# Attention logits on Trainium2: plain logits 1.5 steps ahead in one block of 16 matmuls, one transpose of the maxima, a first step written out

## The chip, the cores and the metric

One core of a Trainium2 chip runs the whole kernel; the other seven idle. The metric is the time of one execution on the device in microseconds, as the median of several runs. PE is TensorE, DVE is VectorE, ACT is ScalarE, POOL is GpSimd, and SP (SyncE) only issues DMAs here.

## What is computed

One transformer block over 16 batches of 128 tokens with 256 features: cross attention with 32 heads of 8 dimensions and rotary positions, then a mixture of eight experts of hidden width 256, every expert computed for every token. All in float32.

```python
def _L0_xattn_ref(x, ctx, pos_map, ctx_pos_map, Wq, Wkv, Wout, bout):
    q = (x @ Wq).reshape(b, n, N_HEADS, HEAD_DIM)
    k, v = jnp.split(ctx @ Wkv, 2, axis=-1)
    ...
    q = apply_axial_rope(q, pos_map)
    k = apply_axial_rope(k, ctx_pos_map)
    logits = jnp.einsum('bqhd,bkhd->bhqk', q, k) * scale
    w = jax.nn.softmax(logits, axis=-1)
    attn = jnp.einsum('bhqk,bkhd->bqhd', w, v)
    ...
    return attn @ Wout + bout
...
x = x + jnp.tanh(g_xattn[0]) * _L0_xattn_ref(_layernorm(x, axis=-1), ctx_1024, ...)
x = x + jnp.tanh(g_ffn[0]) * _L0_ffn_ref(_layernorm(x, axis=-1), ...)
```

## The kernel before

Every engine has its own program, written out by hand in the order in which it issues; semaphores tie them together. Nothing is scheduled by a planner, and each engine works strictly through its list. Attention runs in 16 steps, one a batch, and the experts follow. In step i three batches are in work: f = i + 1 has its plain logits made, b = i its transposed logits, exponentials and products with V, and t = i - 1 its division, output projection and residual.

**Two kinds of logits.** The softmax needs each row's maximum before the exponential. `logits(b, k)` (L1331) makes the plain logits of eight heads: eight matmuls of 31 rows into the two PSUM banks LM. `row_max(b, k)` (L961, DVE) reduces them to 16-bit maxima in MX. `transpose_m` (L1344, PE) transposes the maxima, `m_evac` (L662, ACT) copies them to MT, and `spread_max` (L313, SP) puts them by DMA into the 32nd row of each group of QT; the matching row of KT holds -1. `logits_t(b, k)` (L1357, PE) then makes the transposed logits with 32 rows, so that the maximum is already subtracted, into the two banks LT, and `exps` (L669, ACT) reads them. `attend` (L1373, PE) multiplies by V and by ones. Each batch has four blocks k = 0 to 3 of eight heads (32 heads lie in four groups of 32 partitions, the row tiles): blocks 0 and 1 use row tiles 0 and 1, blocks 2 and 3 use tiles 2 and 3. LM and LT have one buffer each: the logits of a block wait for the maximum of the block before (`max_done`), the transposed logits for the exponential before (`exp_done`).

**The maxima in halves.** After blocks 0 and 1 of a batch, and again after 2 and 3, 16 rows of maxima are transposed, copied and sent: two matmuls, two copies and two DMAs a batch.

**Q and K.** They are made for two batches at once (a pair, m). `transpose_h`, `hT_high` (L640), `hT_low` (L943) and `project_q` make Q in odd steps, `project_k` makes K in even steps (both through `product`, L1247, three matmuls a term since float32 is split into a high and a low part). `rope` (L953, L956, DVE) and `rotate` (L369, L372, POOL) turn them, `high16` (L646, ACT) and `low16` (L379, POOL) split them into two 16-bit parts, and six DMAs of SP (`spread_q` L296, `spread_k` L307) put them on the row tiles. These wait until the last transposed logits of the pair two before are done.

**Other work in the steps.** `project_v` (PE) and `v_evac` (L654); `transpose_o`, `divide` (L969, L973), `transpose_a`, `a_high` (L683), `a_low` (L980), `project_o`; `residual` (L985) with the statistics of the second layernorm (L992, L998); `norm2` on POOL; and in six of the steps a third of an expert's weights is split into its high part (ACT, L737) and low part (`low_third`, POOL, L430). `low16(2, ...)` is the third pair's.

**The start.** Before step 0 come loads, sines, the 8 rotary tables (`tables`, L1275, `table`, L632), the layernorm of x (`stats1_in` L863, `guess1_of`, `rstd1_of`, `shift1`, `norm1` L626), Q and K of the first pairs, and all four blocks of plain logits of batch 0 with block 0 of batch 1. After step 15 the router's weights are worked out on POOL, DVE and ACT while PE begins with the experts, and from about 227 us on PE runs without a stop.

## Time and profile before

| | us |
|---|---|
| median of 3 runs (469.19 to 473.37) | 472.34 |
| the profiled execution's own time | 475.17 |
| its span, first to last instruction | 473.4 |
| PE busy (modelled ends) | 440.7 |
| VectorE busy | 299.5 |
| ScalarE busy | 216.6 |
| GpSimd busy | 206.8 |

The profile comes from one execution. A share over the whole span mixes three stages: the start (to about 47 us), attention (to about 193) and the experts, in which PE is the only busy engine. So the stages are read apart, by windows of time, and within a stage by the waits that end last. In the timeline the instructions of a line that follow each other closely are merged.

### The profile page before, as it was taken

The numbers are of one execution on the slowest core, as the hardware profiler recorded it, in microseconds if no ns is written. First come the engines' busy times: TensorE is split into PE (matmuls) and PEld (weight loads), VectorE is DVE, ScalarE is ACT, GpSimd is POOL, SyncE is SP. The second block draws the span as 40 slices with busy tenths as digits, with TensorE's granted clock in tenths as the row PEclk, the third lists the DMA queues.
The fourth block names the chain that finished last, engine by engine and source line by source line (L and its number), as shares of the span: only waits on it lengthen the run. The fifth ranks groups of instructions, "written<-read, shape, count | busy, mean of one in ns | idle before, by whom it ended". The sixth has DMA issues, their size and how long they took to land.

```text
span 473.4 us, 11325 instructions
## 1 busy us (share of the span) xinstructions
PE 440.7 (93%) x4376; PEld 361.4 (76%) x4376; DVE 299.5 (63%) x567; ACT 216.6 (46%) x375; POOL 206.8 (44%) x226
## 2 busy tenths in 40 slices
PE   1775899999999999998999999999999999999997
PEld 0664676777776666776889888888988888898886
DVE  6847669999999987345656545464544546464555
ACT  3534658778777776482523232223223222322321
POOL 5552748867767645196435051070070280360000
PEclk9978669999999999999999999999999999999999
DMA  7164111211201220003001002001010000000022
GB/s 190 46 193 157 47 35 38 69 35 40 70 15 60 70 70 3 2 9 124 3 1 66 1 0 68 0 1 66 1 53 13 0 0 0 1 1 0 1 88 91
DMA packets 18452, 20.48 MB, mean 43 GB/s; under 512 B 5096, under 2 KB 17128, under 8 KB 18408
## 3 DMA queue, kind: packets, MB, share of 16 engines
q1 hardware_dynamic: 15912, 19.45, 12.4%
q10 hardware_dynamic: 2496, 0.41, 0.5%
q8 instruction: 32, 0.52, 0.4%
q14 instruction: 12, 0.10, 0.1%
HBM read 11.30 MB, written 2.10 MB: 28 GB/s over the span
## 4 chain that ended last, share of the span: by engine, by line
PE 75%; DVE 13%; issue 5%; POOL 4%; DMA 1%; SPq 1%; ACT 0%; DVEq 0%; POOLq 0%
PE PS L1247 61%; DVE MX L961 6%; PE PS L1373 4%; PE PS L1331 3%; PE PS L1357 2%; PE PS L1275 1%; DMA ID<-in_ident 1%; DVE X L985 1%; PE PS L1390 1%; DVE ST L992 1%; DVE SM L953 1%; DVE SM L956 1%; PE PS L1260 1%; PE PS L1384 1%; POOL H L423 1%
## 5 line engine op out<-in xcount | busy, mean ns | idle before, releaser
L1139 DVE TENSOR_TENSOR SM<-SM,PS 128x512 f32<-128x512 f32 x64 | 43.8, 687 | 107.0 <-PE PS L1247 65.5
L801 ACT ACTIVATE SM<-PS 128x512 f32<-128x512 f32 x64 | 38.2, 599 | 140.5 <-PE PS L1247 140.5
L1247 PE MATMUL PS<-H2H,WH 128*128 128x512 f32 x256 | 100.5, 392 | 0.0
L1247 PE MATMUL PS<-H2L,WH 128*128 128x512 f32 x256 | 100.0, 391 | 0.0
L1247 PE MATMUL PS<-H2H,WL 128*128 128x512 f32 x256 | 99.9, 390 | 0.0
L961 DVE TENSOR_REDUCE MX<-PS 128x8 f16<-128x1024 f32 x64 | 77.6, 1213 | 22.7 <-PE PS L1331 22.6
L669 ACT ACTIVATE E<-PS 128x1024 f32<-128x1024 f32 x64 | 65.5, 1023 | 31.4 <-PE PS L1357 30.2
L1247 PE MATMUL PS<-WH,MH 128*128 128x256 f32 x256 | 71.7, 280 | 0.7 <-DVE LG L1017 0.7
L1247 PE MATMUL PS<-WL,MH 128*128 128x256 f32 x256 | 71.6, 280 | 0.0
L1247 PE MATMUL PS<-WH,ML 128*128 128x256 f32 x256 | 71.4, 279 | 0.0
L448 POOL TENSOR_SCALAR WH<-WS 128x512 fp32r<-128x512 f32 x18 | 26.8, 1491 | 70.3 <-PE PS L1247 69.7
L1247 PEld LDWEIGHTS PS<-H2H,WL 128*128 128x128 f32 x256 | 48.1, 188 | 10.3
L1165 DVE SCALAR_TENSOR_TENSOR X<-PS,WT,X 128x256 f32<-128x256 f32 x128 | 53.5, 476 | 3.6 <-POOL WT L573 2.1
L1247 PEld LDWEIGHTS PS<-H2H,WH 128*128 128x128 f32 x256 | 48.1, 188 | 9.7 <-issue 0.5
L1247 PEld LDWEIGHTS PS<-H2L,WH 128*128 128x128 f32 x256 | 48.1, 188 | 8.8
L808 ACT ACTIVATE MH<-SM 128x512 fp32r<-128x512 f32 x64 | 40.0, 629 | 29.8 <-DVE SM L1139 29.8
L1247 PEld LDWEIGHTS PS<-WH,MH 128*128 128x128 f32 x256 | 48.1, 188 | 2.6 <-DVE LG L1017 1.1
L1247 PEld LDWEIGHTS PS<-WL,MH 128*128 128x128 f32 x256 | 48.1, 188 | 1.3
L1247 PEld LDWEIGHTS PS<-WH,ML 128*128 128x128 f32 x256 | 48.1, 188 | 0.0
L1145 DVE TENSOR_TENSOR ML<-SM,MH 128x512 fp32r<-128x512 f32 x64 | 44.2, 696 | 4.7 <-ACT MH L808 3.3
L1373 PE MATMUL PS<-E,VA 128*32 128x128 f32 x1024 | 43.5, 290 | 0.0
L1373 PEld LDWEIGHTS PS<-E,VA 128*32 128x32 f32 x1024 | 25.3, 113 | 7.4 <-issue 2.6
(169 smaller groups left out, 698.7 us busy)
## 6 DMA issues: line engine op xcount, KB each, us to landing
WS<-in_Wexp SPq DMA_DIRECT2D x8, 768.0 KB, 4.5
QK<-Q SPq DMA_DIRECT2D x24, 128.0 KB, 2.1
QK<-K SPq DMA_DIRECT2D x21, 128.0 KB, 2.1
out<-X SPq DMA_DIRECT2D x8, 256.0 KB, 2.2
X<-in_x SPq DMA_DIRECT2D x3, 512.0 KB, 6.1
CTX<-in_ctxT SPq DMA_DIRECT2D x1, 768.0 KB, 5.2
X<-in_x SPq DMA_DIRECT2D x2, 256.0 KB, 4.0
QK<-MT SPq DMA_DIRECT2D x32, 4.0 KB
```

Of the source, the lines that this page charges most:

```text
L448: nc.gpsimd.tensor_scalar(WH[:, slot, c], WS[:, slot, c], 1.0, None, ALU.mult).then_inc(wh_done, 1)
L669: nc.scalar.activation(E[:, k % 2, :], LT.rearrange("p a n -> p (a n)"), ACT.Exp, scale=SCALE).then_inc(exp_done, 1)
L801: nc.scalar.activation(SIL[:, c, :], PS[:, c, :], ACT.Silu).then_inc(silu_done, 1)
L808: nc.scalar.activation(MH[:, par, c, :], MID[:, c, :], ACT.Copy).then_inc(mh_done, 1)
L961: nc.vector.tensor_reduce(MX[:, b % 2, half, :, 4 * part:4 * (part + 1)], LM.rearrange("p j (u n) -> p j u n", u=4), AX_X, ALU.max).then_i ...
L1139: nc.vector.tensor_tensor(MID[:, c, :], SIL[:, c, :], PS[:, 2 + c, :], ALU.mult).then_inc(m_done, 1)
L1145: nc.vector.tensor_tensor(ML[:, par, c, :], MID[:, c, :], MH[:, par, c, :].bitcast(F32), ALU.subtract).then_inc(ml_done, 1)
L1165: nc.vector.scalar_tensor_tensor(X[:, tile, :], o, WT[:, tile, bass.ds(e, 1)], X[:, tile, :], ALU.mult, ALU.add).then_inc(acc_done, 1)
L1247: last = mm(dst, s, m, start=n == 0, stop=n == len(ops) - 1)
L1331: last = mm(LM[:, j, cols], QT[(rows, *at)], KT[(rows, *at)], start=True, stop=True)
L1357: last = mm(LT[:, j, cols], KT[(rows, *at)], QT[(rows, *at)], start=True, stop=True)
L1373: last = mm(OBANK[32 * c:32 * (c + 1), P * k:P * (k + 1)], VA[:, b % 2, 4 * k + c, 32 * s:32 * (s + 1)], E[:, k % 2, P * (4 * s + c):P * ( ...
```

## The change

The row positions of the maxima, the arithmetic and the amount of work stay the same; what moves is when it is issued, and what it waits for.

- Plain logits are two blocks further ahead of the transposed ones than the same block: `block(b, k)` issues the transposed logits of (b, k) and the plain ones of block 4(b+1) + k + 2, alternately, 16 matmuls in one run, after both waits. Before, the plain ones were of 4(b+1) + k + 1, in a group behind. The two kinds are now always on different pairs of row tiles. `row_max` moves by one block in DVE's list accordingly.
- One `transpose_m` of 32 rows a batch, behind block 2, with one `m_evac` and one `spread_max`.
- `project_v` is early in the step, `attend(b, 2)` ahead of the second half of `project_q`.
- The first step is written out by hand on PE, ACT and POOL, and the start is ordered anew on all engines: 10 row maxima are made there instead of 5 (9 with the old step 0), K of pair 2 is made in the start, half of Q's low weights on POOL, the loads of late inputs ahead of the spreads, and the first `transpose_h` waits for its own identity alone (`d_id`), since the two identities have a semaphore each.

SP and POOL, then ACT's first step, DVE's start, and PE:

```diff
-            def spread_max(b, half):
-                sp.wait_ge(mT_sb, 2 * b + half + 1)
-                sp.dma_start(QT[ROWS * (2 * half + 1) - 1:ROWS * (2 * half + 2):ROWS, (b // 2) % 2, :, toks(b)],
-                             MT[:, half, :]).then_inc(m_dma[half], 16)
+            def spread_max(b):
+                sp.wait_ge(mT_sb, b + 1)
+                sp.dma_start(QT[ROWS - 1:P:ROWS, (b // 2) % 2, :, toks(b)], MT[:]).then_inc(m_dma, 16)
             def load_low_rank():
...
             spread_q(0)
-            load_x(3)
-            load_ctx(2)
-            sp.dma_start(BOUT[:], bout.partition_broadcast(P)).then_inc(d_late, 16)
-            sp.dma_start(TRI[:], lower_tri).then_inc(d_late, 16)
-            sp.dma_start(RW[:], Wr.rearrange("(k p) e -> p k e", p=P)).then_inc(d_late, 16)
-            load_x(4)
-            step(-1)
+            spread_k(1)
+            spread_q(1)
+            spread_max(0)
             for e in range(2):
                 sp.dma_start(WS[:, e, :], Wexp[EXPERT[e]]).then_inc(d_ws[e], 16)
             for i in range(B):
...
+            def first_step():
+                rotate(pool, nc.gpsimd, 2, KW, KR, k_terms, k_turn, k_rot)
+                rstd1_of(3)
+                low_third(0, 0)
+                low16(pool, nc.gpsimd, 2, KR, K16, k_hi, k_lo, k_dma)
+                pool.wait_ge(wo_hi, 1)
+                nc.gpsimd.tensor_tensor(PWL[:, 2, :], PW[:, 2, :], PWH[:, 2, :].bitcast(F32),
+                                        ALU.subtract).then_inc(wo_lo, 1)
+                pool.wait_ge(tanh_done, 1)
+                nc.gpsimd.tensor_scalar(TGB[:], BOUT[:], TG2[:, 0:1], None, ALU.mult).then_inc(tgb_done, 1)
+                pool.wait_ge(tgb_done, 1)
+                add_bias(0)
...
+            def first_step():
+                norm1(4)
+                norm1(5)
+                exps(0, 0)
+                exps(0, 1)
+                v_evac(1)
+                hT_high(2)
+                exps(0, 2)
+                m_evac(1)
+                act.wait_ge(d_pw[2], 16)
+                nc.scalar.activation(PWH[:, 2, :], PW[:, 2, :], ACT.Copy).then_inc(wo_hi, 1)
+                high16(2, KR, K16, k_rot, k_hi, k_dma)
+                exps(0, 3)
+                norm1(6)
+                norm1(7)
+                split_third(0)
...
             clear_v()
-            stats1_in((0, 1))
+            stats1_in(0)
             guess1_of(0)
             find_angles(True)
             shift1(0)
             find_angles(False)
             spread_trig()
-            q_weights(0)
+            stats1_in(1)
+            guess1_of(1)
             hT_low(0)
             q_weights(1)
-            stats1_in((2, 3))
-            guess1_of(1)
+            shift1(1)
+            stats1_in(2)
+            guess1_of(2)
             rope(0, KBANK[0], k_ps, KR, KW, k_lo, k_terms)
-            shift1(1)
             rope(0, HBANK, q_ps, QR, QW, q_lo, q_terms)
             rotate(dve, nc.vector, 0, QW, QR, q_terms, q_turn, q_rot)
-            stats1_in((4, 5))
+            hT_low(1)
             low16(dve, nc.vector, 0, QR, Q16, q_hi, q_lo, q_dma)
-            guess1_of(2)
-            hT_low(1)
             rope(1, KBANK[1], k_ps, KR, KW, k_lo, k_terms)
-            shift1(2)
+            rope(1, HBANK, q_ps, QR, QW, q_lo, q_terms)
+            stats1_in(3)
             row_max(0, 0)
             row_max(0, 1)
-            rope(1, HBANK, q_ps, QR, QW, q_lo, q_terms)
             row_max(0, 2)
-            stats1_in((6, 7, 8, 9))
+            stats1_in(4)
             row_max(0, 3)
-            stats1_in((10, 11, 12, 13, 14, 15))
+            shift1(2)
+            row_max(1, 0)
+            rope(2, KBANK[2], k_ps, KR, KW, k_lo, k_terms)
+            row_max(1, 1)
+            stats1_in(5)
+            stats1_in(6)
+            stats1_in(7)
             guess1_of(3)
-            row_max(1, 0)
+            row_max(1, 2)
             hT_low(2)
+            row_max(1, 3)
             shift1(3)
+            row_max(2, 0)
             rope(2, HBANK, q_ps, QR, QW, q_lo, q_terms)
-            for i in range(B):
+            row_max(2, 1)
...
+            def both_logits(b, k, f, kf):
+                logits_t_waits(b, k)
+                logits_waits(f, kf)
+                for n, (head_t, head) in enumerate(zip(heads(b, k), heads(f, kf))):
+                    last_t = logit_t(*head_t)
+                    last = logit(*head)
+                    if n == 7:
+                        last_t.then_inc(p2_ps, 1)
+                        last.then_inc(p1_ps, 1)
+            def block(b, k):
+                n = BLOCKS * (b + 1) + k + 2
+                if n < BLOCKS * B:
+                    both_logits(b, k, *divmod(n, BLOCKS))
+                else:
+                    logits_t(b, k)
+            def transpose_m(b):
+                pe.wait_ge(max_done, BLOCKS * (b + 1))
+                pe.wait_ge(v_done, b + 1)
+                if not b:
+                    pe.wait_ge(d_id16, 16)
+                nc.tensor.transpose(TB16[0:HEADS, 0:P], MX[:, b % 2].rearrange("p a j u -> p (a j u)"),
+                                    ID16[:]).then_inc(mT_ps, 1)
             def attend(b, k):
...
             def step(i):
                 f, b, t = i + 1, i, i - 1
                 final = i == B - 1
-                logits_t(b, 0)
-                if live(f):
-                    logits(f, 1)
+                block(b, 0)
                 if live(t):
                     attend(t, 3)
+                if live(f):
+                    project_v(f)
                 if q_pair(i) is not None:
                     transpose_h(q_pair(i))
                 if h2_pair(i) is not None:
                     transpose_h2(h2_pair(i))
                 if final:
                     router_logits(0)
-                logits_t(b, 1)
-                if live(f):
-                    transpose_m(f, 0)
-                    logits(f, 2)
+                block(b, 1)
                 if live(t):
                     transpose_o(t)
                 attend(b, 0)
                 if final:
                     router_transpose(0)
                     router_logits(1)
-                logits_t(b, 2)
+                block(b, 2)
                 if live(f):
-                    logits(f, 3)
+                    transpose_m(f)
                 attend(b, 1)
                 if live(t):
                     transpose_a(t)
-                if live(f):
-                    project_v(f)
                 if q_pair(i) is not None:
                     project_q(q_pair(i), 0)
                 if k_pair(i) is not None:
...
                 if final:
                     router_transpose(1)
                     router_logits(2)
-                logits_t(b, 3)
-                if live(f + 1):
-                    logits(f + 1, 0)
-                if live(f):
-                    transpose_m(f, 1)
+                block(b, 3)
+                attend(b, 2)
                 if q_pair(i) is not None:
                     project_q(q_pair(i), 1)
-                attend(b, 2)
                 if live(t):
                     project_o(t)
                 if final:
                     router_transpose(2)
                     transpose_h2(PAIRS - 2)
+            def first_step():
+                block(0, 0)
+                transpose_h(2)
+                block(0, 1)
+                attend(0, 0)
+                project_v(1)
+                block(0, 2)
+                transpose_m(1)
+                attend(0, 1)
+                project_q(2, 0)
+                block(0, 3)
+                attend(0, 2)
+                project_q(2, 1)
             transpose_h(0)
             tables(0)
...
             logits(0, 0)
             tables(4)
             logits(0, 1)
-            transpose_h(2)
...
```

Where the steps meet, PE's list reads as follows. This is the end of step 1 and the beginning of step 2 before (L1331 plain logits, L1357 transposed, L1344 transpose of maxima, L1373 `attend`, L1247 projections):

```order
L1344 MATMUL PS<-ID,MX 16x128 [waits v_done,max_done]
L1247 MATMUL PS<-HTH,PWH 128x256 [waits hT_lo]
...
L1373 MATMUL PS<-E,VA 32x128 [waits exp_done]
L1373 MATMUL PS<-E,VA 32x128 x7
L1247 MATMUL PS<-PWH,ATH 128x256 [waits wo_lo,a_lo]
...
L1357 MATMUL PS<-QK 128x128 [waits exp_done,m_dma0]
L1357 MATMUL PS<-QK 128x128 x7
L1331 MATMUL PS<-QK 128x128 [waits max_done]
L1331 MATMUL PS<-QK 128x128 x7
```

And now, the same border of steps 1 and 2 from `attend(1, 2)` on (L1388 plain logits, L1392 transposed, L1449 `attend`, L1290 projections):

```order
L1449 MATMUL PS<-E,VA 32x128 [waits exp_done]
L1449 MATMUL PS<-E,VA 32x128 x7
L1290 MATMUL PS<-HTH,PWH 128x256 [waits hT_lo]
...
L1290 MATMUL PS<-PWH,ATH 128x256 [waits wo_lo,a_lo]
...
L1392 MATMUL PS<-QK 128x128 [waits max_done,exp_done,m_dma]
L1388 MATMUL PS<-QK 128x128
L1392 MATMUL PS<-QK 128x128
L1388 MATMUL PS<-QK 128x128
```

The transpose is gone from this place, the two kinds of logits alternate, and the first of them waits for exponential, maximum and DMA at once.

VectorE's list in the start, before (L961 maxima, L953 and L956 `rope`, L863 statistics, L943 `hT_low`), from the first row maximum to the last ahead of step 0:

```order
L961 TENSOR_REDUCE MX<-PS 128x2x4 [waits p1_ps] x2
L953 TENSOR_TENSOR SM<-PS,TABLES 128x512 [waits q_lo,tab_sb,q_ps]
L956 STREAM_SHUFFLE SM<-PS 128x512
L961 TENSOR_REDUCE MX<-PS 128x2x4 [waits p1_ps]
...
L961 TENSOR_REDUCE MX<-PS 128x2x4 [waits p1_ps]
L943 TENSOR_TENSOR HTL<-PS,HTH 128x512 [waits q_ps,hT_hi]
L878 SCALAR_TENSOR_TENSOR NB<-MV,RS 128x10 [waits rstd1]
```

Now, from the maximum (1,0) on (L996 maxima, L988 and L991 `rope`, L978 `hT_low`):

```order
L996 TENSOR_REDUCE MX<-PS 128x2x4 [waits p1_ps]
L988 TENSOR_TENSOR SM<-PS,TABLES 128x512 [waits k_lo,tab_sb,k_ps]
L991 STREAM_SHUFFLE SM<-PS 128x512
L996 TENSOR_REDUCE MX<-PS 128x2x4 [waits p1_ps]
...
L996 TENSOR_REDUCE MX<-PS 128x2x4 [waits p1_ps]
L978 TENSOR_TENSOR HTL<-PS,HTH 128x512 [waits q_ps,hT_hi]
L996 TENSOR_REDUCE MX<-PS 128x2x4 [waits p1_ps]
L913 SCALAR_TENSOR_TENSOR NB<-MV,RS 128x10 [waits rstd1]
L996 TENSOR_REDUCE MX<-PS 128x2x4 [waits p1_ps]
```

K's `rope` of pair 2 stands between the maxima (1,0) and (1,1), and `hT_low` has two maxima behind it before Q's `rope`.

GpSimd's list around the first step, now (L369 and L372 `rotate`, L408 layernorm, L430 `low_third`, L379 `low16`):

```order
L369 TENSOR_TENSOR SM<-SM,TABLES 128x512 [waits k_terms]
L372 TENSOR_TENSOR SM<-SM 128x512 [waits k_turn]
L408 TENSOR_TENSOR RS<-NW,NHALF 128x10 [waits guess1]
L430 TENSOR_TENSOR WL<-WS,WH 128x512 [waits wh_done]
L379 TENSOR_TENSOR K<-SM,K 128x512 [waits k_dma,k_hi]
L501 TENSOR_TENSOR PWL<-PW,PWH 128x512 [waits wo_hi]
L504 TENSOR_SCALAR TGB<-BOUT,TG 128x256 [waits tanh_done]
L402 TENSOR_TENSOR X<-X,TGB 128x256 [waits tgb_done,h_ready]
L369 TENSOR_TENSOR SM<-SM,TABLES 128x512 [waits q_terms]
```

The third of the expert's weights (L430) stands ahead of K's low part; before, it stood behind the rest of Wout, TGB, the bias and Q's low part, at the end of the step.

## Rows read from the trace of the kernel before

**Rows 1.** The page's 40 slices: busy tenths of VectorE.
```profile
DVE  6847669999999987345656545464544546464555
```

**Rows 2.** Windows, two steps: busy us and instructions of each engine, PEclk, DMA, GB/s.
```profile
116.60:134.90 18.30, 18.01 (x322) 13.39 (x320) 17.07 (x29) 14.44 (x26) 13.45 (x16) 1.00 0.15 47
```

**Rows 3.** Waits of VectorE, 80 to 160 us: total, times, longest.
```profile
DVE MX L961 <- PE PS L1331: 4.1, 12, 0.6
```

**Rows 4.** Timeline, steps' border: start, duration, engine, line, form, [idle before <-releaser].
```profile
121.89 0.22 PE L1344 MATMUL PS<-ID,MX 128*16 128x128 f16 x1
...
122.00 1.22 DVE L961 TENSOR_REDUCE MX<-PS 128x8 f16<-128x1024 f32 x1 [0.17 <-PE PS L1331]
...
122.04 0.39 PE L1247 MATMUL PS<-HTH,PWH 128*128 128x256 f32 x1
...
124.43 0.39 PE L1357 MATMUL PS<-QK 32*128 32x128 f16 x8
...
124.67 0.39 PE L1331 MATMUL PS<-QK 31*128 31x128 f16 x8
...
125.10 1.23 DVE L961 TENSOR_REDUCE MX<-PS 128x8 f16<-128x1024 f32 x1 [0.60 <-PE PS L1331]
```

**Rows 5.** Windows, the stretch with half the granted clock.
```profile
50.00:67.06 17.06, 16.59 (x194) 12.10 (x198) 9.25 (x13) 9.53 (x16) 9.61 (x10) 0.50 0.01 3
```

**Rows 6.** Timeline of the start, ScalarE and PE.
```profile
6.91 1.08 ACT L626 ACTIVATE H<-X,NB,RS 128x256 f32<-128x256 f32 x2
...
10.59 1.09 PE L1260 MATMUL PS<-ID,H 128*128 128x128 f32 x4 [10.59 <-DMA ID<-in_ident]
```

**Rows 7.** Timeline of VectorE, first 73 us.
```profile
27.45 1.23 DVE L961 TENSOR_REDUCE MX<-PS 128x8 f16<-128x1024 f32 x1 [3.11 <-PE PS L1331]
...
45.98 0.69 DVE L953 TENSOR_TENSOR SM<-PS,TABLES 128x512 f32<-128x512 f32 x1 [2.44 <-PE PS L1247]
...
54.86 1.23 DVE L961 TENSOR_REDUCE MX<-PS 128x8 f16<-128x1024 f32 x1 [2.64 <-PE PS L1331]
...
57.23 1.21 DVE L961 TENSOR_REDUCE MX<-PS 128x8 f16<-128x1024 f32 x1
...
72.68 1.19 DVE L961 TENSOR_REDUCE MX<-PS 128x8 f16<-128x1024 f32 x1
```

**Rows 8.** Timeline of PE, two blocks that ran interleaved, full and half clock.
```profile
76.26 0.23 PE L1357 MATMUL PS<-QK 32*128 32x128 f16 x2
...
76.47 0.22 PE L1331 MATMUL PS<-QK 31*128 31x128 f16 x2
...
54.12 0.29 PE L1357 MATMUL PS<-QK 32*128 32x128 f16 x2
...
54.44 0.31 PE L1331 MATMUL PS<-QK 31*128 31x128 f16 x2
```

**Rows 9.** Timeline: an exponential, and a maximum with the logits behind it.
```profile
116.92 1.02 ACT L669 ACTIVATE E<-PS 128x1024 f32<-128x1024 f32 x1 [0.29 <-PE PS L1357]
...
127.31 1.19 DVE L961 TENSOR_REDUCE MX<-PS 128x8 f16<-128x1024 f32 x1
...
128.56 0.40 PE L1331 MATMUL PS<-QK 31*128 31x128 f16 x8
```

**Rows 10.** SP's queue, and K's spreads from 60 to 160 us: issue to landing.
```profile
121.94 1.87 SPq L296 DMA_DIRECT2D QK<-Q  x3
...
DMA to landing us min/median/max: 2.0/2.1/2.7
```

**Rows 11.** Timeline of VectorE, step 13.
```profile
166.46 1.22 DVE L961 TENSOR_REDUCE MX<-PS 128x8 f16<-128x1024 f32 x1 [0.25 <-PE PS L1331]
168.52 1.22 DVE L961 TENSOR_REDUCE MX<-PS 128x8 f16<-128x1024 f32 x1 [0.83 <-PE PS L1331]
```

**Rows 12.** Timeline of GpSimd, first step.
```profile
50.64 1.27 POOL L495 TENSOR_TENSOR PWL<-PW,PWH 128x512 fp32r<-128x512 f32 x1
...
53.00 0.74 POOL L402 TENSOR_TENSOR X<-X,TGB 128x256 f32<-128x256 f32 x1 [0.17 <-POOL TGB L498]
```

225 lines of the change are left out of this document (117 added, 108 removed).

## Prediction

> **What bounds the kernel now.** I read the page's slices first [rows 1]: VectorE is at nine tenths or more from the seventh to the fourteenth slice (71 to 166 us), where attention runs. So I asked the windows for one pair of steps [rows 2]: in 18.30 us VectorE works 17.07, TensorE 18.01 with modelled ends but its weight loads only 13.39, ScalarE 14.44, GpSimd 13.45. So the steady part is VectorE's, and what is to be had there is its idle time: the waits between 80 and 160 us come to 4.1 us, all of them row maxima waiting for plain logits [rows 3]. The timeline shows where: a maximum sits 0.17 us idle behind `a_low` (L980), the next 0.60 us idle behind the rotary terms [rows 4]. In the second case PE was busy all along: `transpose_m` at 121.89, two projections and `attend` from 122.04, `logits_t` at 124.43, the plain logits at 124.67, ending 125.06, and the maximum at 125.10.
>
> Two other stretches are not VectorE's. From 50.00 to 67.06 us the granted clock is 0.50 (the 1.2 GHz level) and PE is the bound, VectorE busy 9.25 of 17.06 [rows 5]. Before that both wait in turns for a serial start: PE's first work waits for an identity until 10.59 [rows 6], VectorE is idle 2.44 us for the projection of pair 2 and 2.64 us for the logits of (2,0) [rows 7]. (f,k) is block k of batch f. After 183 us no row maximum is left in either version; the rest hangs on the end of step 15 and moves with it.
>
> **The packed block.** Now eight matmuls of one kind on two row tiles take 0.39 to 0.40 us, and the other eight start 0.24 later [rows 4]. No 16 written alternately exist before, but PE ran them so where both waits were over: all 16 from 76.26 to 76.69, the last two starting by 76.47 [rows 8]. At the half level the same took 54.12 to 54.75. So I take 0.43 us for 16 (0.63 at half), against 0.63 for two groups in sequence (124.43 to 125.06): 0.2 us of PE saved a block, about 0.4 at half, less in the one block of four that overlaps already. Bounds: 0.4 and 0.63.
>
> From 76.26 to 76.47 the rows start eight groups of two matmuls, so one starts every 14 ns [rows 8]. The Trainium skill (TensorE: Matmul & The Clock Gate, "Wait — 56ns, not 53.3ns?") puts the least start-to-start time at about 25 ns for any matmul; 16 of them would then take 0.40 us of starts, and no block could end sooner than two groups in turn do. The rows disagree, and decide.
>
> **Steady steps.** The count of maxima and the other work of VectorE are unchanged; only their waits change. The least time from the end of one maximum to the start of the next is 0.06 to the first matmul (128.50 to 128.56), 0.40 for eight [rows 9], 0.04 to the reader (125.06 to 125.10) [rows 4]: 0.5. A block of 16 makes it 0.53. Maxima with nothing or only `a_low` (0.41, of which 0.08 overlaps) between them therefore keep a wait of about 0.18, in both steps of a pair. Behind the rotary terms the wait was 0.60 because PE needed 2.4 us from 122.04 to 124.43 and then both groups in turn [rows 4]. The same projections and `attend` stay, but 0.24 of `logits_t` in front of the logits is gone, 0.15 of `transpose_m`, and one change between matmuls of 128 and of 32 rows, about 0.1. Ahead of the even step's wait `project_v` is gone (three matmuls, now early in the step). So 0.60 becomes about 0.1. The idle time of 1.02 a pair (0.17, 0.60 and 0.25 in the even step) becomes 0.45: **0.6 us a pair**. From the maxima at 72.68 to the end of step 11 these are 4.5 pairs: **2.7 us**.
>
> Added waits: each block now waits for the exponential and the maximum before it. Behind it in PE's queue stand `attend` and the projections. An exponential takes 1.02 [rows 9], starts as the block ends, and has 1.2 us of maximum running beside it, so VectorE's wait ends last and the join costs nothing; without that cover an ordinary exponential would add at most what `a_high` and `high16` in front of it on ScalarE take. The maxima's one transpose is followed by one DMA where two were; it leaves half a step before its use.
>
> The spreads of Q and K of a pair are now needed one block earlier. SP issues three of Q in 1.87 us after the last `logits_t` of the pair before, then three of K, which land 2.0 to 2.7 us after issue [rows 10]. That is 1.87 + 1.25 + 2.1 = 5.2 us, at worst 5.9. Their reader is the third block of the next step: 2.4 (maximum and rotary terms) + 3.5 (into the next step) = 5.9 us after the same point. Hidden, with 0.7 to spare.
>
> **Last steps (12 to 14).** There is no rope, and a maximum is idle 0.83 us at 168.52, its start 2.06 behind the one before [rows 11]. Two starts can now be 1.22 + 0.49 = 1.71 apart, or 1.69 by PE's queue: 0.4 saved a step, for two steps. In step 14 one maximum of three is gone (it was made in the start) and the exponentials take over: I give it 1.0, between 0.4 and 1.7. Together **1.8 us**.
>
> **The start.** (1) The first transposes wait for ID alone. The input of `transpose_h(0)`, two ACTIVATEs, ends at 7.99 [rows 6], so they start at 8.1, not 10.59. The tables behind them wait for the sines, so of 2.5 us I keep 1.9 for K's rope; with `hT_low(1)` and `rope(1)` moved forward, the first maximum starts at 24.5 where it was 27.45 [rows 7]: 3.0 earlier. (2) From (0,0) to (2,1) there are nine intervals. Each is at least 1.71: 15.4. Between them stand two short statistics 0.75, six statistics with the aggregates 2.75, `hT_low(2)` 0.6, the ropes of K and Q 1.35 each: 6.8, of which 0.45 at five places lies in the turn, so 4.6. New waits: `hT_low(2)` stands behind `attend`, `project_v(1)`, the ScalarE copies of V and HTH, 2.5 us after its maximum; `rope(2)` of Q waits 1.8 for `project_q(2,1)`. That is 24.3 us, so (2,1) starts at 48.8. I assume the half-level clock comes here again, for about as long; PE's parts of the two waits double, 1.8 us: 50.6 against 57.23, **6.6 earlier**. (3) From (2,1) to (3,2) the trace has 57.23 to 72.68, 15.45, mostly at the half level [rows 5, 7]. By the steady parts it is 1.7 + 6.4 + 2.4 = 10.5. A new wait comes in: GpSimd makes `low_third(0, 0)` ahead of `low16` of K, and ScalarE's half of it only comes after the last exponential of the first step. With it six pieces of about 1.27 us (`low_third`, low16 of K, the Wout rest, the two of Q's rotation, low16 of Q) and three of 0.74 to 0.9 (TGB, two biases) follow each other, 9.9 us [rows 12], and `rope(3)` waits for the last: 1.1 late. With 1.4 for the half level: 13.0, **2.4 less**. If the half level stays away altogether, (3,2) comes 12.7 earlier than now; if it lasts 7 us more, 6.
>
> **Sum.** 6.6 + 2.4 + 2.7 + 1.8 = 13.5. The profiled span of 473.4 becomes 459.9, and its run of 475.17 becomes 461.7. The median of the runs shown, 472.34, lies 2.8 below that run: **459.0**.
>
> **Rivals.**
> - *Only a part of the start comes through.* The first step's waits are larger: `hT_low(2)` and the GpSimd line behind `low_third`, at the half level. For it: VectorE lost 2.44 and 2.64 there before [rows 7]. If the start gives 4.5, half of 9, the sum is 9.0 or less, and the last part may halve: 463.5 to 467.5. Chance 0.20.
> - *The start's gain is taken back.* The first half of attention is limited by ScalarE or GpSimd, whatever VectorE does. Against it: 14.44 and 13.45 of 18.30 [rows 2]. Only the packing would stay, 2.7 + 1.8 less the 0.4 of step 14 and more: 469. Chance 0.08.
> - *The 16 don't pack.* They then take 0.63, as two groups in turn do [rows 4]. Two turns a pair have no other work beside them and each loses 0.2: 0.4 a pair, 2.7 us with the last steps, 461.7. Against it stand both blocks of rows 8. Chance 0.03, part of the forecast's range below. The 25 ns of the Trainium skill (same page and section) would lead here.
> - *Slower: the spreads arrive late.* If the K spreads land over 2.8 us after issue, each pair's third block waits for them, and VectorE with it. To undo 13.5 us over six pairs the delay must be 2.25 beyond that, 5.05 from issue; to end 5 slower, 5.9. K's longest is 2.7 [rows 10]. It would give about 477. Chance 0.04.
> - *Forecast as worked out*, 455 to 463.5: 0.63; better, the half level staying away, 453 to 455, or below: 0.05.
>
> **The numbers.** The forecast and its better side hold 0.68. The range 453 to 467.5 takes in the first rival as well and leaves out the 0.08, the 0.04 and 0.03 below it. About 1% (4.7 us) is what a measurement of this kernel can tell from no change. Below 467.6: 0.88; within: 0.08; above 477: 0.04.
>
> **What would show it.** The 16 interleaved matmuls in 0.43 us; the idle time of maxima from 80 to 160 us at 2 us or less instead of 4.1; the tenth maximum ending near 50 to 52 us; the third block of step 2 with no wait for a DMA; a maximum every 1.7 us in steps 12 to 13; attention's last `residual` 13 us earlier, and the stretch behind it as long as now. A steady pair still at 18.2 us, or PE at the half level beyond the time saved, would make it wrong.

## The result, and the profile after

The changed kernel took 469.04 us, median of 20 runs (465.95 to 471.46), beside 472.36 us for the kernel before on the same chip (20 runs, 468.90 to 474.92): a ratio of 0.9933, 95% interval 0.9910 to 0.9955. That is 3.3 us faster, where 13.3 were forecast (the forecast's 13.5 from the profile's run, rounded on the way to 459.0; 472.34 less 13.5 is 458.8). Ratios leave out one run of all below, 480.73 us of `e4_before_packed`, which was slow, over 1.5% above the fastest of its kernel. The profiled execution took 468.43 us, with a span of 466.6 us: 6.8 less than the span of before.

The page's slices of VectorE and the granted clock after; the first answers to [rows 1]:

```profile
DVE  7985499999999694337565454644546455464545
...
PEclk9995699999999899999999999999999999999999
```

VectorE is at nine tenths earlier, but the fourteenth digit of the clock now shows a short dip near 160 us too. Here are windows of two steps, and of the half-level stretch (1.2 GHz) in the start, answering to [rows 2] and [rows 5]. From 24.0 to 33.4 us, ahead of that stretch, PE was busy 7.36 of 9.40 us at the full level.

```profile
114.00:132.00 18.00, 15.98 (x314) 11.81 (x314) 16.97 (x30) 13.83 (x24) 13.34 (x15) 1.00 0.15 47
...
33.40:50.40 17.00, 10.48 (x132) 7.51 (x132) 8.21 (x24) 7.53 (x12) 4.50 (x3) 0.50 0.23 89
```

PE's work in a pair fell from 18.01 to 15.98 us, and yet the pair only from 18.25 to 18.00. VectorE's waits from 80 to 160 us, answering to [rows 3]:

```profile
DVE MX L996 <- PE PS L1388: 3.9, 9, 1.1
DVE SM L988 <- PE PS L1290: 0.9, 4, 0.2
DVE ATL L1015 <- ACT ATH L703: 0.4, 2, 0.2
```

The maxima wait 3.9 us, where 4.1 stood before and 2 or less was forecast. But the changed kernel is about 8 us ahead here, and from 150 us on the window holds a part of step 12, which it did not before. From 70 to 150 us, nearly the same steps as before's 80 to 160:

```profile
DVE MX L996 <- PE PS L1388: 2.5, 9, 0.3
DVE SM L988 <- PE PS L1290: 0.9, 4, 0.2
DVE ATL L1015 <- ACT ATH L703: 0.2, 1, 0.2
```

So the maxima's waits fell by 1.6 us, and a new one of 0.9 came in that the forecast did not have: four times the rope waits for Q's projection. VectorE in the start, answering to [rows 7]: the first maximum, (1,2), `hT_low(2)`, the rope of Q of pair 2, (2,1), and (3,2).

```profile
23.78 1.22 DVE L996 TENSOR_REDUCE MX<-PS 128x8 f16<-128x1024 f32 x1 [0.32 <-PE PS L1388]
...
37.31 1.22 DVE L996 TENSOR_REDUCE MX<-PS 128x8 f16<-128x1024 f32 x1
42.18 0.69 DVE L978 TENSOR_TENSOR HTL<-PS,HTH 128x512 fp32r<-128x512 f32 x1 [3.65 <-ACT HTH L660]
...
50.59 0.69 DVE L988 TENSOR_TENSOR SM<-PS,TABLES 128x512 f32<-128x512 f32 x1 [4.53 <-PE PS L1290]
...
51.83 1.21 DVE L996 TENSOR_REDUCE MX<-PS 128x8 f16<-128x1024 f32 x1
...
63.77 1.21 DVE L996 TENSOR_REDUCE MX<-PS 128x8 f16<-128x1024 f32 x1
```

Maximum against maximum, the start looks as forecast: (3,2) at 63.77 instead of 72.68, 8.9 earlier (9.0 forecast). But this comparison flatters the change. Each maximum now stands one block earlier in its step than the maximum of the same number did, so it comes early against all the work around it. The exponential E of a block has the same place in both kernels, so from here on the ledger goes by the starts of the exponentials: (3,0), (12,0) and (15,3), first before, then after.

```profile
78.79 1.00 ACT L669 ACTIVATE E<-PS 128x1024 f32<-128x1024 f32 x1
...
159.79 1.02 ACT L669 ACTIVATE E<-PS 128x1024 f32<-128x1024 f32 x1 [0.51 <-PE PS L1357]
...
191.68 1.03 ACT L669 ACTIVATE E<-PS 128x1024 f32<-128x1024 f32 x1 [1.33 <-PE PS L1357]
```

```profile
71.80 1.01 ACT L689 ACTIVATE E<-PS 128x1024 f32<-128x1024 f32 x1
...
151.98 1.03 ACT L689 ACTIVATE E<-PS 128x1024 f32<-128x1024 f32 x1 [0.96 <-PE PS L1392]
...
184.92 1.03 ACT L689 ACTIVATE E<-PS 128x1024 f32<-128x1024 f32 x1 [1.33 <-PE PS L1392]
```

So the gain is 7.0 us at (3,0), 7.8 at (12,0) and 6.8 at (15,3); (14,0), at 176.16 before and 170.51 after, is 5.7 earlier. Steps 12 and 13 give back 2.2, and step 14 gains 1.1. In step 12 PE waits for a transfer (waits of PE from 150 to 175 us; SP's queue; the time to landing of K's copies over the whole run, answering to [rows 10]):

```profile
PE PS L1392 <- DMA QK<-K: 2.3, 1, 2.3
...
152.00 1.84 SPq L314 DMA_DIRECT2D QK<-K  x3
...
DMA to landing us min/median/max: 2.0/2.1/4.0
```

The block of 16, one turn between two maxima (the last matmul of the block is the row of 114.35; answering to [rows 4, 8, 9]):

```profile
112.80 1.21 DVE L996 TENSOR_REDUCE MX<-PS 128x8 f16<-128x1024 f32 x1
...
114.16 0.21 PE L1392 MATMUL PS<-QK 32*128 32x128 f16 x1 [0.25 <-DVE MX L996]
...
114.35 0.21 PE L1388 MATMUL PS<-QK 31*128 31x128 f16 x1
...
114.60 1.03 ACT L689 ACTIVATE E<-PS 128x1024 f32<-128x1024 f32 x1 [0.49 <-PE PS L1392]
114.64 1.22 DVE L996 TENSOR_REDUCE MX<-PS 128x8 f16<-128x1024 f32 x1 [0.29 <-PE PS L1388]
```

The 16 take 0.40 us from 114.16 to 114.56 (0.43 forecast), but they start 0.15 behind the maximum's end at 114.01, not 0.06, and the turn is 0.63 us, not 0.53.

### The profile page after: what moved, and what is told of

Same layout as the page of the kernel before. It is cut to its first block, busy times and chain, and to the rows that moved or that the text cites. A ratio compares the mean times of both kernels' runs of the same rounds, so it can differ in the third digit from the quotient of the medians.

```text
span 466.6 us, 11258 instructions
## 1 busy us (share of the span) xinstructions
PE 422.7 (91%) x4360; PEld 346.9 (74%) x4360; DVE 299.9 (64%) x565; ACT 211.7 (45%) x359; POOL 207.9 (45%) x228
## 4 chain that ended last, share of the span: by engine, by line
PE 64%; DVE 21%; issue 7%; POOL 5%; DMA 1%; ACT 1%; SPq 1%; DVEq 0%; POOLq 0%; ACTq 0%
PE PS L1290 57%; DVE MX L996 9%; PE PS L1449 3%; PE PS L1392 2%; DVE SM L988 2%; DVE ST L1027 1%; DVE SM L991 1%; DVE X L1020 1%; DVE HTL L978 1%; DVE ST L898 1%; PE PS L1388 1%; DMA QK<-K 1%; DVE RSUM L1004 1%; DMA QK<-Q 1%; DVE AT L1008 1%
## 5 line engine op out<-in xcount | busy, mean ns | idle before, releaser
L1290 PE MATMUL PS<-H2H,WH 128*128 128x512 f32 x256 | 100.5, 393 | 0.0
L1290 PE MATMUL PS<-H2L,WH 128*128 128x512 f32 x256 | 100.0, 391 | 0.0
L1290 PE MATMUL PS<-H2H,WL 128*128 128x512 f32 x256 | 99.9, 390 | 0.0
L996 DVE TENSOR_REDUCE MX<-PS 128x8 f16<-128x1024 f32 x64 | 77.6, 1212 | 12.1 <-PE PS L1388 12.0
L1290 PE MATMUL PS<-WH,MH 128*128 128x256 f32 x256 | 71.7, 280 | 0.6 <-DVE LG L1052 0.6
L1290 PE MATMUL PS<-WL,MH 128*128 128x256 f32 x256 | 71.6, 280 | 0.0
L1290 PE MATMUL PS<-WH,ML 128*128 128x256 f32 x256 | 71.4, 279 | 0.0
L1290 PEld LDWEIGHTS PS<-H2H,WL 128*128 128x128 f32 x256 | 48.1, 188 | 10.3
L1290 PEld LDWEIGHTS PS<-H2H,WH 128*128 128x128 f32 x256 | 48.1, 188 | 9.7 <-issue 0.5
L1290 PEld LDWEIGHTS PS<-H2L,WH 128*128 128x128 f32 x256 | 48.1, 188 | 8.7
L1290 PEld LDWEIGHTS PS<-WH,MH 128*128 128x128 f32 x256 | 48.1, 188 | 2.5 <-DVE LG L1052 1.1
L1392 PE MATMUL PS<-QK 32*128 32x128 f16 x512 | 27.2, 223 | 25.1 <-DVE MX L996 22.6
L1290 PEld LDWEIGHTS PS<-WL,MH 128*128 128x128 f32 x256 | 48.1, 188 | 1.3
L1290 PEld LDWEIGHTS PS<-WH,ML 128*128 128x128 f32 x256 | 48.1, 188 | 0.0
L1392 PEld LDWEIGHTS PS<-QK 32*128 32x128 f16 x512 | 16.7, 95 | 38.6 <-issue 22.9
```

What stands on the lines that cost most here:

```text
L996: nc.vector.tensor_reduce(MX[:, b % 2, half, :, 4 * part:4 * (part + 1)], LM.rearrange("p j (u n) -> p j u n", u=4), AX_X, ALU.max).then_i ...
L1290: last = mm(dst, s, m, start=n == 0, stop=n == len(ops) - 1)
L1392: return mm(LT[:, j, cols], KT[(rows, *at)], QT[(rows, *at)], start=True, stop=True)
```

## The experiments

There are fifteen runs below, in four groups (e1 to e4), each group on a chip of its own; those of a group share their runs of the kernel before. "Clock" is the median over the runs of the mean granted clock; "pair" is half the time from the exponential (6,0) to (10,0) in the profile; "step 12" is (12,0) to (13,0). Ratios are to the kernel before of the same group, and only they compare kernels of different groups. They are not the quotients of the medians; the two differ by up to 0.25%. "At an equal clock" compares the lines of time against clock through the runs of two kernels, read at 0.974.

| kernel | runs | median us | ratio (95%) | clock | pair | step 12 |
|---|---|---|---|---|---|---|
| before, all four groups | 88 | 471.36 | | 0.978 | 18.25 | 8.49 |
| changed, first study | 20 | 469.04 | 0.9933 (0.9910 to 0.9955) | 0.974 | 18.00 | 10.67 |
| e1_after_again | 12 | 469.43 | 0.9940 (0.9909 to 0.9970) | 0.972 | 18.00 | 10.62 |
| e1_wait_order | 10 | 467.50 | 0.9901 (0.9866 to 0.9936) | 0.975 | 17.82 | 9.72 |
| e1_hT_early | 6 | 465.64 | 0.9892 (0.9855 to 0.9929) | 0.973 | 18.02 | 10.45 |
| e1_k_on_scalar | 10 | 466.99 | 0.9915 (0.9883 to 0.9946) | 0.976 | 18.00 | 8.33 |
| e2_two_groups | 6 | 465.81 | 0.9866 (0.9821 to 0.9911) | 0.976 | 17.77 | 8.25 |
| e2_filler | 12 | 470.28 | 0.9969 (0.9937 to 1.0000) | 0.973 | 18.00 | 10.73 |
| e2_three_mends | 6 | 462.04 | 0.9790 (0.9743 to 0.9838) | 0.983 | 17.81 | 8.21 |
| e2_id_joined | 12 | 469.44 | 0.9949 (0.9919 to 0.9979) | 0.978 | 18.02 | 8.92 |
| e3_groups_mends | 6 | 461.82 | 0.9795 (0.9747 to 0.9844) | 0.980 | 17.77 | 8.25 |
| e3_mixed | 6 | 462.65 | 0.9814 (0.9770 to 0.9859) | 0.978 | 17.77 | 8.25 |
| e3_mixed_q | 6 | 462.65 | 0.9815 (0.9770 to 0.9859) | 0.981 | 17.88 | 8.26 |
| e3_before_id | 12 | 469.80 | 0.9973 (0.9942 to 1.0004) | 0.978 | 18.25 | 8.49 |
| e4_before_again | 12 | 471.75 | 0.9988 (0.9948 to 1.0027) | 0.976 | 18.25 | 8.49 |
| e4_before_packed | 12 | 475.78 | 1.0056 (1.0028 to 1.0084) | 0.978 | 18.70 | 8.55 |
| e4_mixed_q_first | 6 | 461.53 | 0.9769 (0.9723 to 0.9816) | 0.980 | 17.77 | 9.58 |

### The changed kernel and the kernel before once more

> The changed kernel once more, on the same chip as the three that follow, to compare them with. Between 466 and 471 us. The theory that the length of the half-level clock decides how one run differs from the next expects the runs with a lower mean granted clock to be the longer ones, about 2.6 us for each 0.01 of the mean clock, as the 20 runs so far have it (0.981 with 465.95 us, 0.962 with 471.46 us).

It came to 469.43 us, and the slope again to about 2.3 us for 0.01 of the clock. For the kernel before it is 3.1 over its 88 runs (0.01 is about 9.4 us more at the half level).

> The kernel before once more. Theory A (the profile of the forecast had an unusually long half-level stretch, 50 to 67 us): another profile has under 24 us at the half level, its exponential (2,0) comes 2 to 5 us earlier than 70.2 us, and from there to the exponential (15,3) it takes the same 121.4 us within 0.3. Rival: the start is the same within 1 us, and the 2.8 us between that run and the median lie elsewhere.

Theory A holds. The new profile of before has (2,0) at 67.58 instead of 70.24, and (3,0) here:

```profile
67.58 1.02 ACT L669 ACTIVATE E<-PS 128x1024 f32<-128x1024 f32 x1 [0.80 <-PE PS L1357]
...
76.14 1.00 ACT L669 ACTIVATE E<-PS 128x1024 f32<-128x1024 f32 x1
```

From (2,0) to (15,3) both profiles of before take 121.43 or 121.44 us. All their difference lies in the start. The same kernel reached (3,0) 2.65 us apart, with 27 us at the half level ahead of it in one profile (of a run 2.8 over the median shown) and 24 in the other. The changed kernel's two profiles differ likewise: (3,0) at 71.80 with 20.5 us at the half level ahead of it, and at 74.88 with 24. So the first profile of each sets a slow start against a quick one, and gives a start gain of 7.0 us. The second profiles have 24 us at the half level each, and give 1.3 (3.2 by the maxima (3,2), at 70.02 and 66.84). From (3,0) to (12,0) both pairs give 0.8.

### The turn of 0.63 us

> Theory A (the turn from one maximum to the next is 0.63 us instead of 0.53 because the block's wait for the maximum is an instruction of its own, with a second waiting instruction behind it): with the wait for the exponential first and the wait for the maximum on the first weight load, the first matmul starts 0.06 us after the maximum's end instead of 0.15. Exposed turns are about two a step, so the steady pair goes from 17.99 to about 17.7 us and the whole is 1.5 to 2.5 us shorter. Rival (PE needs 0.15 us from any semaphore to the first of 16 interleaved matmuls, since the weights of four row tiles have to be loaded): nothing changes, 0.15 us stays, and the time is within 0.5 us of the changed kernel's.

```diff
             def both_logits(b, k, f, kf):
-                logits_t_waits(b, k)
                 logits_waits(f, kf)
+                logits_t_waits(b, k)
```

Two maxima of this kernel in the same place of the step:

```profile
115.44 1.22 DVE L996 TENSOR_REDUCE MX<-PS 128x8 f16<-128x1024 f32 x1
...
117.19 1.23 DVE L996 TENSOR_REDUCE MX<-PS 128x8 f16<-128x1024 f32 x1 [0.21 <-PE PS L1388]
```

The turn is 117.19 − 116.66 = 0.53 us, and elsewhere the first matmul starts 0.06 behind the maximum's end (114.20 to 114.26): theory A on the turn. The pair gains 0.18, somewhat less than expected. The median is 1.9 lower, 1.0 of it at an equal clock. The changed kernel's list has the maximum's wait first of three ("waits max_done,exp_done,m_dma"). That this one is an instruction of its own, with the exponential's on the weight load behind it, is a reading of that list: the trace does not show such an instruction, only what the order costs.

### Is packing worth anything?

> The same order of work as the changed kernel, but each block runs its transposed logits as one group of eight on two row tiles and the plain ones behind as a second, with the waits of each ahead of it. Theory A (the packing is worth 0.2 us a block, the eight matmuls of the second group starting 0.24 us later): the turn between two maxima goes from 0.63 to about 0.78 us, a steady pair from 18.0 to about 18.4 us, and the whole is 2.5 to 4 us longer than the changed kernel. Rival (VectorE's work fills a pair whatever PE does): the pair stays at 18.0 to 18.1 us and the whole within 1 us.

```diff
-                    both_logits(b, k, *divmod(n, BLOCKS))
+                    logits_t(b, k)
+                    logits(*divmod(n, BLOCKS))
```

Both theories are wrong in sign: written as two groups the kernel is *faster* than the changed one, 3.5 us by the ratios (0.9866 against 0.9940, whose intervals only just part), and the pair is 0.23 shorter. Rows of one block show a part of it:

```profile
112.90 1.19 DVE L996 TENSOR_REDUCE MX<-PS 128x8 f16<-128x1024 f32 x1
...
113.58 0.40 PE L1392 MATMUL PS<-QK 32*128 32x128 f16 x8
...
114.02 1.02 ACT L689 ACTIVATE E<-PS 128x1024 f32<-128x1024 f32 x1 [0.18 <-PE PS L1392]
...
114.14 0.39 PE L1388 MATMUL PS<-QK 31*128 31x128 f16 x8 [0.17 <-DVE MX L996]
```

The transposed logits wait for an exponential that is long done. They run at 113.58, while the maximum still does (to 114.09), and only the plain eight are left for the turn: first start 0.05 behind the maximum, 0.39 for eight. The exponential starts at 114.02, before the maximum's end; in the packed block it starts 0.59 after it (114.60 against 114.01). So the packed block takes the transposed logits, and the exponential and `attend` behind them, out of the maximum's shadow and saves nothing in the turn.

But this edit also takes away the second wait ahead of the block, and most of the 0.23 us is that: with the packed block kept and only the two waits exchanged (`e1_wait_order`) the pair is 17.82, against 17.77 here. Holding the transposed logits back is thus worth 0.05 us a pair. With the other mends the two forms come out alike too (`e2_three_mends` 0.9790, `e3_groups_mends` 0.9795).

Nor is the packing lost in the two groups. Where both waits are over, PE runs them interleaved though they are written one behind the other, all 16 from 109.69 to 110.11:

```profile
109.69 0.23 PE L1392 MATMUL PS<-QK 32*128 32x128 f16 x2
109.71 0.23 PE L1388 MATMUL PS<-QK 31*128 31x128 f16 x2
...
109.86 0.22 PE L1392 MATMUL PS<-QK 32*128 32x128 f16 x2
109.89 0.22 PE L1388 MATMUL PS<-QK 31*128 31x128 f16 x2
```

The two kinds stand on different pairs of row tiles here, as in the changed kernel.

> The kernel before with one part of the change: in three of the four blocks of a step the transposed and the plain logits run as one block of 16 that waits for the exponential and the maximum before it; no lead, no other move. Theory A (the transposed logits could run while the maximum still does, and holding them back puts 0.1 to 0.2 us and the work behind them later): a steady pair, 18.25 us in maxima before, is 0.1 to 0.4 us longer, and the whole 1 to 3 us longer. The forecast's view (0.2 us of PE saved a block): a pair 0.3 to 0.4 us shorter and the whole 2 to 3 us shorter.

```diff
-                logits_t(b, 2)
                 if live(f):
-                    logits(f, 3)
+                    both(b, 2, f, 3)
```

(likewise for blocks 0 and 3). The time goes the way of theory A: the pair is 0.45 us longer, the median 3.9 above before's 471.89, and the ratio gives 2.6 (1.3 to 4.0). The waits of VectorE from 80 to 160 us are 5.9 instead of the 4.1 of [rows 3]:

```profile
DVE MX L961 <- PE PS L1349: 5.9, 12, 0.6
```

But this is not the changed kernel's block. In the old order blocks 0 and 2 have their plain logits on the *same* two row tiles as their transposed ones, and there alternate writing packs nothing: the 16 of such a block start over 0.41 us and take 0.63, as two groups in turn do.

```profile
105.47 0.23 PE L1348 MATMUL PS<-QK 32*128 32x128 f16 x2
...
105.88 0.22 PE L1349 MATMUL PS<-QK 31*128 31x128 f16 x2
```

Its waits are also in the order that costs 0.15 us. So the 0.45 holds three things: the held-back logits, 0.63 instead of 0.40 behind the maximum, and the order of the waits. It is no measure of the packing. What the runs do separate is this: the new order of work as two groups makes a pair of 18.25 into 17.77; joined blocks with the waits exchanged 17.82; joined blocks as in the changed kernel 18.00.

### The wait for the spread of K

> The three copies of K into the row groups for pair 7 are issued from ScalarE's queue, two behind the exponential (11,3) and one behind (12,0), instead of from SyncE's behind the three of Q. Theory A (the third block of step 12 waits 2.3 us because the last copy of K is issued at 153.2 and lands 4 us later): the last copy is issued near 153 but beside those of Q, and lands by 155.5; the wait for a transfer in step 12 goes from 2.3 to under 0.5 us, and the whole is 1.5 to 2 us shorter. Rival (what is late is the transfers, six of 128 KB, and not their issue): the last lands near 157 all the same, the wait stays at about 2 us, and so does the time.

```diff
+                if i == B - 5:
+                    spread_k(PAIRS - 1, ((0, 0), (2, 0)))
...
+                if i == B - 4:
+                    spread_k(PAIRS - 1, ((1, 1),))
```

(the first behind `exps(11, 3)`, the second behind `exps(12, 0)`; SP leaves out its own for that pair). Waits of PE from 150 to 175 us:

```profile
PE PS L1397 <- DMA QK<-K: 0.9, 1, 0.9
```

The wait fell from 2.3 to 0.9, and step 12 from 10.67 to 8.33. But the longest landing is still 3.8 us: theory A on what the issue costs, and the rival is right that the transfers themselves run longer here. The two are not separated further. That the transfers run longer for this pair could be read in before's trace: [rows 10] ends at 160 us, and K's last spreads are issued from 160.3 to 162.3 there, with these times to landing:

```profile
DMA to landing us min/median/max: 2.5/2.8/3.4
```

The median is 2.4 lower, but only 0.7 at an equal clock, and step 12 says why. `e2_id_joined` waits for K as well, yet has no half-level stretch there:

```profile
PE PS L1393 <- DMA QK<-K: 1.8, 1, 1.8
```

Its step 12 takes 8.92 us. So the wait itself costs about 0.6 us against the 8.33 here. `e1_after_again`, with a wait of 2.0 us and 3.4 us at the half level, takes 10.62: the other 1.7 come with the half level. Whether the wait brings that stretch on is not shown, but the profiles lean that way: of the six with a wait of 1.8 us or more, five have a half-level stretch in or at step 12, of the seven with 1.0 or less only one. In `e2_two_groups`, where only the plain eight wait for K, the wait was 0.8 without any of this.

### The first step

> ScalarE copies HTH of pair 2 behind the exponential (0,0) instead of behind (0,1) and the copy of V. Theory A (the queue of ScalarE is what makes VectorE wait 3.7 us for it): hT_low(2) no longer waits that long, the maximum (3,2) comes up to 3 us earlier than 63.8 us, and the whole is 2 to 3 us shorter. Rival (the half-level clock makes PE the bound of the first step, so that the wait only moves to the rope of Q of pair 2, which waits 4.5 us for its projection now): that wait grows by what the other loses, (3,2) stays within 0.5 us of 63.8, and the time is the same.

```diff
                 exps(0, 0)
+                hT_high(2)
                 exps(0, 1)
                 v_evac(1)
-                hT_high(2)
```

Theory A on the wait. VectorE in the first step (`hT_low(2)`, maxima, the rope of Q of pair 2):

```profile
42.06 0.68 DVE L978 TENSOR_TENSOR HTL<-PS,HTH 128x512 fp32r<-128x512 f32 x1
...
45.48 1.23 DVE L996 TENSOR_REDUCE MX<-PS 128x8 f16<-128x1024 f32 x1 [1.20 <-PE PS L1388]
50.18 0.69 DVE L988 TENSOR_TENSOR SM<-PS,TABLES 128x512 f32<-128x512 f32 x1 [3.48 <-PE PS L1290]
```

The wait of 3.65 is gone, the next grew by less than 1, and the rope's fell from 4.53 to 3.48. From the exponential (0,0) to (2,0) it took 24.7 us against 28.4 in `e1_after_again` and 28.2 in the first profile. The maximum (3,2) came at 63.92, where the rival had it, but the 63.8 it was to be compared with had 20.5 us at the half level ahead of it; `e1_after_again`, with 24 us as here, has 66.84. The median is 3.8 lower (3.2 at an equal clock, 2.3 by the ratios, whose intervals overlap).

> The first transposes wait for both identities again. Theory A (the start's chain goes over these transposes, as the forecast had it with 1.9 us): the first maximum comes 1.5 to 2.5 us later than 23.8 us, and the whole is 1.5 to 2.5 us longer than the changed kernel. Rival (the start is bound by the sines and the tables, the identity only happened to be waited for): the first maximum comes less than 0.5 us later and the time is the same.

The first transposes started at 10.34 instead of 7.78, and the first maximum at 26.2, where the changed kernel has 23.8 and 24.5. So the chain does go over them. But the times don't tell the two apart: the ratios are 0.9949 and 0.9940, and only at an equal clock is it 1.5 longer (the clock is 0.978 here, 0.972 there).

> The kernel before with one part of the change: the first transposes and the tables wait for ID alone, and ID16 has its own semaphore for the first transpose of the maxima. Theory A (the start is worth what the first maximum gains): the first maximum comes 1.5 to 2 us earlier than 27.5 us and the whole is 1.5 to 2 us shorter than before. Rival (the start's gain needs the moved work around it, or is taken back at the half level): under 0.7 us.

```diff
-            sp.dma_start(ID[:], ident).then_inc(d_const, 16)
+            sp.dma_start(ID[:], ident).then_inc(d_id, 16)
...
-                    pe.wait_ge(d_const, 16 * 2)
+                    pe.wait_ge(d_id, 16)
```

The first maximum came at 25.8 (27.45 and 28.3 in before's profiles), the median 1.0 lower, with an interval of the ratio that reaches 1. Theory A on the maximum; on the whole it is inconclusive, between 0 and 2 us.

### The half-level clock

> The four transposes of pair 2 in the first step are done six times over into the same place, which changes no result: PE is then busy from 35.7 to about 38.1 us, where it stood idle until 38.7. The changed kernel's runs had a median clock of 0.972 to 0.974 (24 to 26 us at the half level), the kernel before 0.978 (21 us). Theory A (PE's idle stretch in the first step is what brings, or keeps, the half level from 33 to 50 us): fewer us at the half level, a median clock of 0.978 or more, and about 1.5 to 3 us shorter. Rival (the half level does not hang on that stretch): the same clock, and the time within 0.5 us.

```diff
-                for b in range(2):
+                for b in [0, 1] * (6 if m == 2 else 1):
```

The profile has fewer half-level us from 33.4 to 50.4 (a mean granted clock of 0.60 instead of 0.50), but more later. Over 12 runs the clock is the same (0.973) and the time 1.4 us longer by the ratios, within their scatter: the rival on the clock. Filling one gap of PE doesn't move the sum.

### Putting it together

> The three edits of the first series together: the wait for the maximum last, the copy of HTH ahead of the exponential (0,1), K of pair 7 from ScalarE's queue. Alone they came to 467.50, 465.64 and 466.99 us against 469.43. If they add up, 1.9 + 3.8 + 2.4 = 8.1 us, it is 461.3 us. If a part of each was the run's clock (at an equal mean clock of 0.974 they gave 1.0, 3.2 and 0.7), it is 463.5 to 464.5 us.

462.04 us, close to the full sum. Its clock is the highest of the study (0.983), so the gains at an equal clock and the gain in clock came together.

> Two groups instead of the packed block, with the early copy of HTH and K of pair 7 from ScalarE's queue. Theory A (packing loses because the transposed logits, ready long before the maximum ends, are held back for it): each edit keeps its worth, so the time is 465.8 less 3 for the copy of HTH less 0.3 for K (its wait is only 0.8 us here): 462.5 us, a steady pair at 17.8 us, as with the packed block and the reordered wait (462.0). Rival (the two groups cost at the half level in the first step, 1.04 us against 0.65 a block): from the exponential (0,0) to (5,0) it takes 1 to 2 us more than the three edits with the packed block did (51.2 us), and what the steady pairs save is gone.

461.82 us, 0.7 under theory A's 462.5, with the pair of 17.77. The rival is right on the start ((0,0) to (5,0) in 52.7 us against 51.2) but not on the sum.

> The packed block in steps 0 and 1, where the clock is at the half level, and two groups from step 2 on; the early copy of HTH and K of pair 7 from ScalarE's queue as before, and in the packed block the wait for the maximum last. Theory A (packing is worth something only where PE is the bound, which is at the half level): exponential (0,0) to (5,0) in 51 us, a steady pair at 17.75 us, and 461 us, 0.5 to 1.5 less than with either alone. Rival: the two forms cost the same in the start and the whole is within 0.5 us of two groups all along.

462.65 us: (0,0) to (5,0) took 49.1 us, less than either, in a profile with a short half-level stretch; the median shows none of it, and is 0.8 us above that of two groups all along, within their scatter. Nearer the rival.

> The mixed form with the second half of Q's projection ahead of `attend` in the block's queue instead of behind it, in every step. Theory A (the rotary terms wait for PE's queue: 3.5 to 4.5 us for pair 2 at the half level, 0.2 us four times from 70 to 150 us): the wait for pair 2 falls by 0.9 us, the 0.2 waits go, a pair is 0.2 us shorter, the whole 1.5 to 2.5 us shorter than the mixed form. Rival (what `attend` is late then keeps the exponentials, or PE, waiting): the pair stays and the whole is within 0.5 us.

The waits of the rope from 70 to 150 us are gone, but those of the maxima went from 2.0 to 3.3 there, and the pair from 17.77 to 17.88. The rival: the delay of `attend` costs what the rope gains.

> The mixed form with the second half of Q's projection ahead of `attend` in the first step alone. Theory A: the first step keeps what the swap gave it (exponential (0,0) to (3,0) in 31.2 us instead of 31.5), a steady pair is back at 17.99 us between exponentials (18.15 with the swap in every step), and the whole is 461.5 to 462 us. Rival: all of it is within the scatter of the mixed form, 462.65.

461.53 us is the lowest median of the study, 0.9769 of before (0.9723 to 0.9816), but `e3_groups_mends` and `e2_three_mends` are within its scatter. (0,0) to (3,0) took 32.0 us in its profile, not 31.2, so the first part of theory A isn't shown. Step 12 has a half-level stretch from 152.8 to 156.2 us and took 9.58 instead of 8.25, without a wait for K.

## Why the prediction was wrong

13.5 us were forecast from the profile. By the exponentials, the profiles give 6.8, and the medians of the first study 3.3 (over all groups, 88 runs of before and 32 of the changed kernel, 471.36 and 469.28: 2.1).

| term | forecast | profile against profile |
|---|---|---|
| start | 9.0 | 7.0 by exponentials; 8.9 by maxima; with the second profiles 1.3 and 3.2 |
| steady, to (12,0) | 2.7 | 0.8 |
| steps 12 and 13 | 0.8 | −2.2 |
| step 14 | 1.0 | 1.1 |

- **The start, 9.0: the first failed step.** The single times came within about 1 us: the first maximum at 23.8 (24.5 forecast), (2,1) at 51.8 (50.6), (3,2) 8.9 earlier (9.0). That agreement is in part luck. First, a maximum that now stands a block earlier in its step is not a kernel that much further on: 2 of the 9 us were never there. Second, "I assume the half-level clock comes here again, for about as long" did not hold in this pair of profiles: 27 us ahead of (3,0) before, 20.5 after. With 24 in both, the start is worth 1.3 us by the exponentials. The two new waits named there were larger than put: 3.7 us for `hT_low(2)` and 4.5 for the rope, 8.2 together against 2.5 + 1.8 + 1.8 = 6.1. The first rival had this right, and `e1_hT_early` shows that the order of ScalarE's queue was the cause of the first of them. The `low16` behind `low_third` was not late: the rope of pair 3 waited 0.2 us, for PE.
- **The base of the sum.** Before's profile was a run with 27 us at the half level where the median of 88 runs is 21; at 3.1 us for 0.01 of the clock that makes 2.2 of the 2.8 us by which that run lay above the median. The sum took the gain from a slow start and then the 2.8 off again, as if a change of the start would keep both. The changed kernel's runs have more at the half level (25), which costs 1.1 to 1.4. At an equal clock of 0.974 the lines through the two kernels' runs are 4.7 us apart, the medians 2.1; the clock explains about half of that difference, and the lines miss the medians by the rest.
- **"0.43 us for 16, against 0.63 for two groups in sequence: 0.2 us of PE saved a block": the duration was right, the saving wrong.** The interleaved 16 took 0.40. But the 0.63 of [rows 4] is of two groups on the same pair of row tiles (block 0, "waits m_dma0", and the plain block 1). Once the plain logits are a block further ahead the two kinds are on different tiles, and where both waits are over PE interleaves them however they are written, as in 109.69 above and in the 76.26 of [rows 8]. And where the exponential is long done, the transposed eight run beside the maximum. Writing them as one block added nothing to that.
- **"VectorE's wait ends last and the join costs nothing": false, and the main error of the steady part.** The join costs the exponential its early start, 0.59 us in the rows above. For a pair that is worth only 0.05 us. What it did cost is the second wait ahead of the block: the matmuls start 0.15 instead of 0.06 behind the maximum, and the turn is 0.63 instead of the forecast's 0.53. Exchanging the waits gave both numbers and 0.18 us a pair. Together these make 18.25 into 18.00 instead of 17.77. The forecast's 0.6 a pair also left out a wait altogether: the rope's for Q's projection, 0.9 us over four pairs.
- **"Hidden, with 0.7 to spare": true in steps with a rope, false in step 12.** At its own worst landing it had only 0.1 to spare (1.87 + 1.25 + 2.7 = 5.8 against 5.9). The 3.5 us "into the next step" were of a step with rotary terms; step 12 has none, the block comes sooner, and the transfers were late too (longest landing 4.0 us instead of 2.7). That they are late for this pair stood in before's trace already, just behind the window of [rows 10] (see the row of 2.5/2.8/3.4 above). This was the mechanism of the rival called "slower", in one pair of six. It turned the 0.8 of steps 12 and 13 into a loss of 2.2, of which the wait is about 0.6 and the stretch at the half level from 159.7 to 163.1 us about 1.7.
- **Step 14 and the tail: right.** 1.1 us where 1.0 was forecast; behind the exponential (15,3) the gain is unchanged, 6.8.
- **The rivals.** The 16 did pack, at 14 ns a start or less (16 starts from 114.16 to 114.35). The rival with 469 us gives the right time by luck, with the wrong mechanism: ScalarE and GpSimd, busy 13.83 and 13.34 of 18.00 us, don't bound the pairs, and ScalarE held VectorE up only once, by the order of its queue. The first rival, that only a part of the start comes through, was nearest to what happened. None of the rivals said that packing could cost. The range left the time out by 1.5 us.

## What to carry to other kernels

Before two groups are merged to pack them, look whether they already run interleaved as they are, and whether both waits end together; if not, the earlier group loses the time it had in the other's shadow, and the order of the two waits begins to count. To compare a window of two versions, shift it by what the one is ahead, and let no window end just before the case that has the least slack. To read how far one version is ahead of another, compare an instruction that has the same place in the order of both, not the n-th of a kind that was moved. And before a start with a half-level stretch is taken as the base, take a second profile of it: this kernel's own starts lie 2.7 us apart.
